# Turning the row maxima on VectorE instead of TensorE in an attention and FFN kernel

## What was changed

The TensorE transposition and the copy out of the PSUM are gone. VectorE writes four 32x32 transposes of the split maxima, straight after the split and before its next row maximum, into an SBUF tile from which the DMAs read. The ring of three banks holds scores alone, with one slot left out at the end of every 128 scores so that a loop body begins in the same bank. For the first chunk the turn also stands right behind its split, in the first phase.

```diff
-        mx_parts = sb("mx_parts", [P, P], fp32r)
-        mx_rows = sb("mx_rows", [PARTS * MPC, P], fp32)
+        mx_parts = sb("mx_parts", [P, PARTS * MPC], fp32r)
+        mx_turned = sb("mx_turned", [PARTS * MPC, P], fp32)
...
         def slot(n):
-            return n + (n + 9) // EPC
+            return n + (n + 1) // (G * STEPS)
...
+        def same_bank_before(n):
+            return max((m for m in range(n) if (slot(n) - slot(m)) % RING == 0), default=None)
...
-                sp.wait_ge(mx_copied, c + 1)
+                sp.wait_ge(mx_turned_done, QUADS * (c + 1))
...
-            def transpose_max(c, dst):
-                pe.wait_ge(mx_split, c + 1)
-                nc.tensor.transpose(dst[:, 0:P], mx_parts[:, :].bitcast(fp32), ident_f[:, :])\
-                  .then_inc(mx_transposed, 1)
...
-                if before == turned_slot(turned):
-
-                    if not (last and turned == 3):
-                        pe.wait_ge(mx_copied, 4 * i + turned + 2)
-                elif before >= 0:
-
-                    pe.wait_ge(exp_done, 2 * QC * EPC * i + before - turned)
+                before = same_bank_before(n)
+                if before is not None:
+
+                    pe.wait_ge(exp_done, 2 * QC * EPC * i + before + 1)
...
                     times_v(t, j)
-                    if j % KT == 4 and not (last and j == STEPS - 4):
-
-                        k = j // KT
-                        pe.wait_ge(exp_done, 2 * QC * EPC * i + EPC * k + 21)
-                        transpose_max(4 * i + k + 1, turned_bank(k))
...
-            def copy_rows(c, src):
-                dve.wait_ge(mx_transposed, c + 1)
-
+            def turn_max(c):
                 dve.wait_ge(shift_loaded, SHIFT_LOAD * c)
-                nc.vector.tensor_copy(mx_rows[:, :], src[0:PARTS * MPC, 0:P]).then_inc(mx_copied, 1)
+                dve.wait_ge(mx_split, c + 1)
+                for quad in range(QUADS):
+                    rows = slice(32 * quad, 32 * (quad + 1))
+                    nc.vector.transpose(mx_turned[:, rows], mx_parts[rows, :].bitcast(fp32)).then_inc(mx_turned_done, 1)
...
                             if r == MPC:
                                 split_max(0, 0)
+                                turn_max(0)
...
-                    if maxima[s] == FIRST_T + 1:
-                        copy_rows(0, first_mx_t)
...
-            nc.vector.memset(mx_parts[:, PARTS * MPC:P].bitcast(fp32), 0.0)
...
                         if j % KT == 3 and more and r % 2 == 0:
                             split_max_first(4 * i + c, c)
                             split_max(4 * i + c, c)
-                        if j % KT == 4 and more and r % 2 == 0:
-                            copy_rows(4 * i + c, turned_bank(c - 1))
+                            turn_max(4 * i + c)
```

More of the change, by code:

```diff
@@ L61, in build_attention_ffn_block @@
     RING = 3
+    QUADS = P // 32
     EPC = KT * G
-    FIRST_T = MPC + 1
     PAIR_AFTER = (2, 4, 6)
@@ L167, in slot @@
         def slot(n):
-            return n + (n + 9) // EPC
-        def turned_slot(k):
-            return slot(EPC * k + 22) + 1
+            return n + (n + 1) // (G * STEPS)
         def score_bank(n):
             return bank[slot(n) % RING]
-        def turned_bank(k):
-            return bank[turned_slot(k) % RING]
+        def same_bank_before(n):
+            return max((m for m in range(n) if (slot(n) - slot(m)) % RING == 0), default=None)
         pv = bank[3]
         p1_bank = [bank[b % 4] for b in range(8)]
-        first_mx_t = bank[4 + 2 * ((FIRST_T + 1) % 2)]
-        mx_part = [mx_parts[:, 0:PARTS * MPC].rearrange("p (half a m) -> p half a m", half=HALVES, a=PARTS)[:, :, k, :]
+        mx_part = [mx_parts[:, :].rearrange("p (half a m) -> p half a m", half=HALVES, a=PARTS)[:, :, k, :]
                    for k in range(PARTS)]
@@ L219, in build_attention_ffn_block @@
         mscore_free = [sem(f"mscore_free{k}") for k in range(2)]
-        mx_step, mx_split, mx_transposed = sem("mx_step"), sem("mx_split"), sem("mx_transposed")
-        mx_copied, shift_loaded = sem("mx_copied"), sem("shift_loaded")
+        mx_step, mx_split = sem("mx_step"), sem("mx_split")
+        mx_turned_done, shift_loaded = sem("mx_turned_done"), sem("shift_loaded")
         score_full = sem("score_full")
@@ L319, in load_shift @@
                     sp.dma_start(q_stack[p][at:at + PARTS, qc, :, :].bitcast(fp32).rearrange("a h q -> a (h q)"),
-                                 mx_rows[half * MPC:(half + 1) * MPC, :]).then_inc(shift_loaded, 16)
+                                 mx_turned[half * MPC:(half + 1) * MPC, :]).then_inc(shift_loaded, 16)
             def phase1(i, last, load=None):
@@ L489, in max_scores @@
                     ins.then_inc(mscore_full, 1)
-            def transpose_max(c, dst):
-                pe.wait_ge(mx_split, c + 1)
-                nc.tensor.transpose(dst[:, 0:P], mx_parts[:, :].bitcast(fp32), ident_f[:, :])\
-                  .then_inc(mx_transposed, 1)
-            def first_turned():
-                pe.wait_ge(mscore_free[(FIRST_T + 1) % 2], (FIRST_T + 1) // 2)
-                transpose_max(0, first_mx_t)
             def first_maxima(r):
@@ L505, in first_maxima @@
                     pe.wait_ge(q_loaded[0][r // MPC], STACK_LOAD)
-                if r == FIRST_T + 1:
-                    pe.wait_ge(mx_copied, 1)
                 for half in range(2):
@@ L519, in scores @@
                     pe.wait_ge(shift_loaded, SHIFT_LOAD * (4 * i + n // EPC + 1))
-                before = slot(n) - RING
-                turned = (before - turned_slot(0)) // (EPC + 1)
-                if before == turned_slot(turned):
-                    if not (last and turned == 3):
-                        pe.wait_ge(mx_copied, 4 * i + turned + 2)
-                elif before >= 0:
-                    pe.wait_ge(exp_done, 2 * QC * EPC * i + before - turned)
+                before = same_bank_before(n)
+                if before is not None:
+                    pe.wait_ge(exp_done, 2 * QC * EPC * i + before + 1)
                 nc.tensor.matmul(score_bank(n), k_stack[p][at, h, kt * P:(kt + 1) * P],
@@ L574, in phase1 @@
                         ins.then_inc(proj_done, 1)
-                        if first == FIRST_T + 1 and b == 1:
-                            first_turned()
                         if first is not None and b in PAIR_AFTER:
@@ L772, in _ @@
             pe.wait_ge(pv_free, START + GROUPS * QC)
-            pe.wait_ge(mx_copied, GROUPS * QC)
             pe.wait_ge(exp_done, GROUPS * QC * EPC)
```

## What the kernel has to compute

```python
# x: (4, 1024, 256) fp32, 16 heads of 16; FFN 256 -> 1024 -> 256 with int8 weights and scales
q, k, v = proj(wq), proj(wk), proj(wv)
q, k = apply_rope(q, k, sin, cos)                     # on the first 8 of a head's 16 elements
att = softmax(einsum('bhqd,bhkd->bhqk', q, k) / 4)
y = einsum('bhqk,bhkd->bhqd', att, v)
x = layernorm(x + y @ wo.T)
gate, up = silu(x @ w_gate * s_gate), x @ w_up * s_up
out = layernorm(x + (gate * up) @ w_down * s_down)
```

## Where the time went without the edit

| | before |
|---|---|
| time, median of 3 (lowest to highest) | 1026.29 us (1025.74 to 1026.47) |
| the profiled execution: its time, its span | 1026.31 us, 1024.5 us |
| granted TensorE clock, mean | 0.994 |
| PE busy | 969.4 us (95%) |
| VectorE (DVE) busy | 801.6 us (78%) |
| ScalarE (ACT) busy | 693.6 us (68%) |
| busy between 120 and 770 us: PE, DVE, ACT | 623.33, 584.27, 518.87 of 650.00 us |
| transposition L493 on PE, x32 | 328 ns median |
| copy L998 on DVE, x32 | 273 ns median |
| splits L986 and L990 on DVE, x32 each | 165 and 176 ns median |
| weight load of L493 idle until ACT L805 | 26.0 us in 31 times |

### One profiled run, no edit

One profiled execution on the slowest core, in us unless ns is written; L12 is line 12 of the kernel. 1 busy time (PEld: TensorE's weight loads), 2 busy tenths in 40 slices (PEclk: granted clock), 3 DMA queues, 4 the chain that ended last, 5 costly groups with the idle time before them and its releaser, 6 DMA issues.

```text
span 1024.5 us, 19878 instructions
## 1 busy us (share of the span) xinstructions
PE 969.4 (95%) x5888; PEld 519.1 (51%) x5888; DVE 801.6 (78%) x990; ACT 693.6 (68%) x1305; POOL 219.0 (21%) x167
## 2 busy tenths in 40 slices
PE   7999999999999999999999999999999899999995
PEld 5877433333333333333333333333333688888884
DVE  4368799899999999999999899998971466666665
ACT  4332577878778778788788887788777645545542
POOL 5764400000000000000000000000002466666643
PEclk9999899999999999999999999999999999999998
DMA  8894103323033130331304313034202222222001
GB/s 269 236 316 179 74 23 54 55 41 52 22 61 49 36 52 22 52 59 35 52 22 68 52 28 52 22 52 67 71 27 68 70 65 83 82 82 77 26 21 42
DMA packets 47729, 72.14 MB, mean 70 GB/s; under 512 B 9809, under 2 KB 21713, under 8 KB 47697
## 3 DMA queue, kind: packets, MB, share of 16 engines
q1 hardware_dynamic: 43456, 67.54, 28.3%
q10 hardware_dynamic: 4240, 4.19, 1.2%
HBM read 45.49 MB, written 25.69 MB: 69 GB/s over the span
## 4 chain that ended last, share of the span: by engine, by line
PE 76%; ACT 15%; issue 4%; DVE 4%; DMA 0%; POOL 0%; DVEq 0%; POOLq 0%; SPq 0%; ACTq 0%
PE ps L597 25%; PE ps L529 23%; ACT probs L805 14%; PE ps L694 9%; PE ps L564 6%; PE ps L734 5%; PE ps L571 2%; PE ps L618 2%; PE ps L484 1%; DVE mx L976 1%; PE ps L626 1%; PE ps L493 1%; DVE x L1104 1%; DVE fused L1145 1%; ACT silu L891 1%
## 5 line engine op out<-in xcount | busy, mean ns | idle before, releaser
L976 DVE TENSOR_REDUCE mx<-ps 128x1 f32<-128x1024 f32 x512 | 602.9, 1219 | 65.6 <-PE ps L484 65.0
L805 ACT ACTIVATE probs<-ps 128x512 f32<-128x512 f32 x1024 | 532.8, 603 | 141.2 <-PE ps L529 141.0
L529 PE MATMUL ps<-q_stack,k_stack 50*128 50x512 f32 x1024 | 376.9, 447 | 27.1 <-ACT probs L805 10.9
L484 PE MATMUL ps<-k_stack,q_stack 48*128 48x512 f32 x1024 | 394.5, 466 | 1.5 <-DVE mx L976 1.3
L529 PEld LDWEIGHTS ps<-q_stack,k_stack 50*128 50x128 f32 x1024 | 168.7, 184 | 321.1 <-ACT probs L805 292.9
L597 PE MATMUL ps<-probs,v_ones 128*32 128x512 f32 x2048 | 274.4, 608 | 3.0 <-ACT probs L805 1.0
L484 PEld LDWEIGHTS ps<-k_stack,q_stack 48*128 48x128 f32 x1024 | 165.5, 184 | 20.9 <-issue 3.5
L1242 POOL COPY v_ones<-v_all 128x512 f32 (+1 forms) x16 | 9.9, 617 | 580.3 <-PE ps L597 580.3
L1145 DVE SCALAR_TENSOR_TENSOR fused<-ps,su_sb,silu 128x512 f32<-128x512 f32 x64 | 47.3, 748 | 66.3 <-ACT silu L891 56.8
L1331 POOL TENSOR_TENSOR f_lo<-fused,f_hi 128x512 fp32r<-128x512 f32 x64 | 84.6, 1323 | 61.6 <-ACT f_hi L896 60.7
L896 ACT ACTIVATE f_hi<-fused 128x512 fp32r<-128x512 f32 x64 | 40.4, 631 | 66.6 <-DVE fused L1145 66.6
(11 more groups left out here) (85 smaller groups left out, 789.4 us busy)
## 6 DMA issues: line engine op xcount, KB each, us to landing
k_stack<-k_parts SPq DMA_DIRECT2D x96, 128.0 KB, 4.6
q_stack<-q_parts SPq DMA_DIRECT2D x192, 64.0 KB, 4.8
q_parts<-parts SPq DMA_DIRECT2D x16, 512.0 KB, 4.7
k_parts<-parts SPq DMA_DIRECT2D x16, 512.0 KB, 3.3
x_raw<-x_cols SPq DMA_DIRECT2D x8, 512.0 KB, 6.5
y_raw<-o_sb SPq DMA_DIRECT2D x128, 32.0 KB
y_in<-y_raw SPq DMA_DIRECT2D x16, 256.0 KB
r_in<-row_rinv SPq DMA_DIRECT2D x16, 256.0 KB
```

Source lines behind the costliest of these rows:

```text
L484: ins = nc.tensor.matmul(mscore[r % 2][:, half * NB:(half + 1) * NB], q_stack[p][at, qc, h, qt * P:(qt + 1) * P], k_stack[p][at, h, half * ...
L529: nc.tensor.matmul(score_bank(n), k_stack[p][at, h, kt * P:(kt + 1) * P], q_stack[p][at, qc, h, :], start=True, stop=True).then_inc(score_ ...
L805: nc.scalar.activation(probs[:, rt % 2, h, :], score_bank(G * rt + h), ACT.Exp, scale=SCALE)\
L976: nc.vector.tensor_reduce(out=mx[:, (r // MPC) % 2, at:at + 1], in_=mscore[r % 2], axis=AX.X, op=ALU.max).then_inc(mscore_free[r % 2], 1)
```

## Timing with the edit

Change in run time: +1.2%.

| | before | after |
|---|---|---|
| time, median (lowest to highest) of 4 runs | 1026.24 us (1025.74 to 1026.47) | 1039.6 us (1038.76 to 1042.4) |
| profiled execution: time, span | 1026.31 us, 1024.5 us | 1038.76 us, 1036.9 us |
| PE, DVE, ACT busy | 969.4, 801.6, 693.6 us | 977.5, 817.4, 699.7 us |
| granted TensorE clock, mean | 0.994 | 0.994 |

The change made the kernel slower: the ratio is 1.012, with a 95% interval of 1.0079 to 1.0162. The granted clock is the same, so the 12.4 us between the two spans are not the clock's.

The account below looks back on a forecast made before the run. TensorE's order of work was taken to bound the attention phase (busy 623 of 650 us). Saving 7.8 us less 3.1 us given back, first phase 0, takes 4.7 us off 1026.3: 1021.6 us, range 1018 to 1027 us.

Parts of the forecast that it names:

- The gain, 0.25 us a chunk: Attention phase, TensorE: each transposition removed saves 0.25 us of the path, 31 x 0.25 = 7.8 us at most.
- The path and the mechanism: Attention phase: transposes between two row maxima free the next even row's buffer late, delaying the third plain half, then the fourth score.
- a slack of 0.35 to 0.5 us: TensorE's third plain half, 0.57 us ahead of the fourth score, can slip 0.35 to 0.5 us before pushing it.
- The burst's length: VectorE, between two row maxima: four 32x32 transposes take 0.32 to 0.68 us, likeliest 0.5 us, estimated from small operations.
- A slip of 0.58 us: Next even row's buffer in the attention phase: free about 0.5 us late from the burst, besides 0.08 us from the split.
- 0.1 us a chunk: Attention phase: what is left beyond the slack, 0 to 0.2 us, taken as 0.1 us; 31 x 0.1 = 3.1 us given back.
- The prediction's own way to slower: Transposes of 0.25 us or more: 1 us burst, score slips 0.65 us, 12 us added, 1038 us; slower by over 0.2%: 0.13.

## Looking back

### Why the prediction was wrong

**What costs the time.** Four 32x32 transposes in a row hold VectorE for 0.90 us between two row maxima, once in each of 31 chunks. The next maxima come 1.0 to 1.1 us late, and the third of a step's four matmuls of plain scores slips by 1.03 us on TensorE because its buffer is not free. It can slip by 0.35 us before it pushes the step's fourth score (the slack), so the step ends 0.69 us late. Against it stand 0.25 us saved by the transposition that left TensorE. The time of a chunk of eight steps went from 21.25 to 21.68 us at full clock, and over the 30 chunk periods of the attention phase 12.9 us were added; the spans differ by 12.4 us, since the work ahead of that phase gained 0.6 us. With the transposes left out and their waits kept a chunk took 20.99 us; with all four kept but one in each of four steps, 21.08 us.

**The gain, 0.25 us a chunk: right.** The prediction read what TensorE's transposition costs as the difference of two steps, 2.86 and 2.61 us. With no transposes on either engine a chunk was 0.26 us shorter than before, 31 x 0.26 = 8.1 us against the 7.8 us forecast.

**The path and the mechanism: right.** It named the chain from a late row maximum through the buffer of the plain row to the fourth score, and a slack of 0.35 to 0.5 us. Two transposes in a row, four in a row and four spread over two steps all gave 0.34 to 0.35 us, the lower end.

**The burst's length: the step that failed.** "4 x 0.08 to 4 x 0.17 = 0.32 to 0.68 us, likeliest 0.5 us" was taken from small operations that overlap: each lasts 0.17 us and the next starts after 0.08 us. The transposes last 0.20 us each and start (0.90 - 0.20) / 3 = 0.23 us apart; they do not overlap one another. So the four took 0.90 us. Even the upper bound of 0.68 us was too short, because it held the duration of another operation for a bound on this one.

**A term was missing too.** The transposes wait for the end of the split, and the sum had nothing for that wait. With the wait kept and the transposes left out, the next row maximum started 2.84 us after the pair ahead of it, 0.23 us later than the 2.61 us that are usual without a wait. At one place read in both timelines, the first transpose starts 0.28 us after the second instruction of the split and the next maximum 407.66 to 408.77 = 1.11 us after it, where it was 0.22 us before; that is 0.89 us, the wait included. The other 0.12 us of the 1.01 us stand in front of the split, which starts 2.39 us after the pair of maxima instead of 2.27 us. No run isolates why; the last section gives the rows.

**A threshold turns that error into the sign.** A slip of 0.58 us (0.5 us of burst and 0.08 us of split) less 0.35 to 0.5 us of slack was taken as 0.1 us a chunk. The real slip of 1.03 us less 0.35 us is 0.7 us. Not quite twice the slip is seven times the loss, and by these steps 31 x (0.69 - 0.25) = 13.6 us are added where 4.7 us should have gone; the medians differ by 13.4 us. The prediction's own way to slower, a burst of 1 us that makes the fourth score slip by 0.65 us, gave 1038 us, and 1039.6 us was measured; it had no row for the price of a transpose and gave this way a chance of 0.13.

**The sum of the work says little.** VectorE had 8 x 0.24 = 1.9 us of idle in a chunk for 0.9 us of new work, and one transpose a step cost 0.09 us a chunk. Packed into one place the same work cost 0.69 us.

The Trainium skill, in "VectorE: DVE Perf Modes", section "Rules for kernel authors", advises to lower the number of VectorE operations rather than their semaphores. The runs agree: one transpose over 128 partitions took 0.21 us where four over 32 took 0.90 us, and in a kernel in which no semaphore was incremented behind them four still took 0.84 us.

### What to carry to other kernels

In this kernel, work moved to an engine with idle time was paid by the longest piece that stands in one place, less the slack of the buffers between the two engines, and not by the engine's idle share; read the slack as the time between the first instruction that would wait and the one that must not slip, less what the engine has to do in between (here 0.57 us apart, of which 0.35 us were free). Where a loss begins at a threshold and the new operation has no row of its own, give the case beyond the threshold a real share of the forecast. If small operations must go between two long ones, try one in each step, or one instruction for all. Both took the loss away here, but each in a kernel whose shift no longer came from the transposes; the complete kernel that spread them over two steps was no faster than the kernel before.

### What the runs showed of the hardware

- A 32x32 fp32 transpose on VectorE took 0.20 us and the next one started after 0.23 us, or after 0.21 us where no semaphore was incremented behind each, while two small arithmetic operations of 0.17 us started 0.08 us apart. A row maximum behind the last transpose started 0.14 us after it, so these two did overlap.
- A transpose of 128x32 took 0.21 us, against 0.20 us for one of 32x32: here the time did not grow with the partitions. The Trainium skill, "Vector Engine (DVE) Microarchitecture Reference", section "The reshape front-end and per-opcode configuration", says that a 32x32 reorder array sits in front of each bank of 32 channels. This agrees with the 0.21 us for four blocks at once.
- Waiting for the split's end costs too. In the kernel with the wait kept and no transpose behind it, VectorE's timeline has the next reduction 0.37 us after the second instruction of the split, where it was 0.22 us at the place shown of the kernel before and 0.13 us in most of its chunks:

```profile
416.84 2.36 DVE L950 TENSOR_REDUCE mx<-ps 128x1 f32<-128x1024 f32 x2 [0.24 <-PE ps L483]
419.11 0.16 DVE L960 TENSOR_SCALAR mx_parts<-mx 128x16 fp32r<-128x16 f32 x1
419.31 0.18 DVE L964 SCALAR_TENSOR_TENSOR mx_parts<-mx,mx_parts 128x16 fp32r<-128x16 f32 x1
419.68 4.73 DVE L950 TENSOR_REDUCE mx<-ps 128x1 f32<-128x1024 f32 x4 [0.20 <-DVE mx_parts L964]
```

The bracket names the split as what ended the idle time. Part of the 1.01 us is thus the wait and not the transposes.

- The next chunk's split started 0.12 us later where transposes of 32 partitions had run. Behind a pair of reductions the split starts 2.27 us after the pair's start in the kernel before, with no transposes and with the one of 128x32, but 2.38 to 2.39 us after it in most chunks of the kernels with two or four transposes of 32 partitions each, five to eight steps after the last of them. No run isolates which property of the transposes does it.
